# Low rank of two batches on 64 rows of the array each, x A^T in four column strips for four batches

**Profiler page.** The page is one execution under the profiler, slowest core; times in us unless marked ns, Lnnn a source line. Parts: engine busy times, 40 slices in busy tenths (PEclk is TensorE's granted clock), DMA queues, the critical chain, the costliest instruction groups (busy, mean ns, idle before and its releaser), DMA issues.

```text
span 1548.1 us, 29232 instructions
## 1 busy us (share of the span) xinstructions
PE 1532.4 (99%) x8481; PEld 1262.0 (82%) x8481; DVE 875.0 (57%) x1170; ACT 629.9 (41%) x1231; POOL 465.0 (30%) x459
## 2 busy tenths in 40 slices
PE   8899999999999999999999999999999999999998
PEld 7688888888888888888888888888888888888887
DVE  6855555545556555555465565555655655545554
ACT  5534334444344343444343444434434344434342
POOL 4432332323323223223232232232232322323320
PEclk9999999999999999999999999999999999999999
DMA  8545445454454444544544544445445445444442
GB/s 266 159 150 156 141 154 160 142 162 119 149 183 132 149 141 149 161 147 147 167 122 149 180 136 149 130 152 169 139 147 163 134 149 174 136 155 126 148 150 82
DMA packets 119360, 232.99 MB, mean 150 GB/s; under 512 B 17842, under 2 KB 50612, under 8 KB 119348
## 3 DMA queue, kind: packets, MB, share of 16 engines
q1 hardware_dynamic: 118772, 231.81, 47.8%
q10 hardware_dynamic: 576, 1.05, 0.2%
HBM read 164.10 MB, written 68.68 MB: 150 GB/s over the span
## 4 chain that ended last, share of the span: by engine, by line
PE 96%; issue 1%; POOL 1%; SPq 1%; DMA 1%; DVE 0%; ACT 0%; POOLq 0%
PE a_ps L305 44%; PE b_ps L305 22%; PE c_ps L305 11%; PE xa_ps L314 4%; PE out_ps L329 4%; PE out_ps L331 4%; PE out_ps L330 4%; PE a_ps L321 2%; PE b_ps L321 1%; PE c_ps L321 1%; DMA wc_raw<-cond_w_dram 1%; POOL x_sum L860 0%; POOL wc_lo L881 0%; POOL wc_raw L876 0%; POOL x_sum L867 0%
## 5 line engine op out<-in xcount | busy, mean ns | idle before, releaser
L305 PE MATMUL a_ps<-w_parts,x_hi 128*128 128x512 f32 x2016 | 620.6, 389 | 0.0
L305 PEld LDWEIGHTS a_ps<-w_parts,x_hi 128*128 128x128 f32 x2016 | 378.4, 188 | 78.6
L305 PE MATMUL a_ps<-w_parts,x_lo 128*128 128x512 f32 x1008 | 392.1, 389 | 0.0
L305 PE MATMUL b_ps<-w_parts,x_hi 128*128 128x512 f32 x1008 | 315.2, 394 | 0.0
L710 DVE TENSOR_TENSOR x_lo<-x_sum,x_hi 128x512 fp32r<-128x512 f32 x252 | 189.7, 753 | 115.8 <-ACT x_hi L511 115.6
L305 PEld LDWEIGHTS b_ps<-w_parts,x_hi 128*128 128x128 f32 x1008 | 187.3, 188 | 43.7 <-issue 6.3
L305 PEld LDWEIGHTS a_ps<-w_parts,x_lo 128*128 128x128 f32 x1008 | 189.2, 188 | 39.3
L305 PE MATMUL b_ps<-w_parts,x_lo 128*128 128x512 f32 x504 | 196.5, 390 | 0.0
L525 ACT CAST z_parts<-m 128x512 fp32r<-128x512 f32 x128 | 79.6, 622 | 283.5 <-DVE m L727 283.5
L881 POOL TENSOR_TENSOR wc_lo<-wc_raw,wc_hi 128x256 fp32r<-128x256 f32 x64 | 50.2, 784 | 461.2 <-ACT wc_hi L560 461.2
L727 DVE TENSOR_TENSOR m<-c_ps,m 128x512 f32<-128x512 f32 x64 | 44.2, 691 | 214.4 <-PE c_ps L321 214.4
(11 more groups left out here) (83 smaller groups left out, 1878.2 us busy)
## 6 DMA issues: line engine op xcount, KB each, us to landing
b_sel<-b_scratch SPq DMA_DIRECT2D x512, 128.0 KB, 2.7
out_dram<-arena SPq DMA_DIRECT2D x256, 256.0 KB, 2.8
x_raw<-x_t_dram SPq DMA_DIRECT2D x32, 1024.0 KB, 5.7
arena<-x_t_dram SPq DMA_DIRECT2D x31, 1024.0 KB, 5.0
a_sel<-a_t_dram SPq DMA_DIRECT2D x128, 128.0 KB, 4.9
wc_raw<-cond_w_dram SPq DMA_DIRECT2D x128, 64.0 KB, 3.1
arena<-w_t_dram SPq DMA_DIRECT2D x2, 1024.0 KB, 9.3
arena<-w_t_dram ACTq DMA_DIRECT2D x4, 256.0 KB, 5.5
```

What stands on the lines that cost most here:

```text
L305: mm = nc.tensor.matmul(bank[:, :], lhs[s][:, t], w_parts[s][:, v, k, :], start=OPENS[s] and k == 0 and v == 0 and lhs is x_hi, stop=k == ...
```

**Timings so far.**

| what | value |
|---|---|
| time, median of three runs | 1548.58 us (1547.97 to 1548.65) |
| the profiled execution's own time | 1549.94 us |
| span of the profile | 1548.1 us |
| TensorE matmul (PE) busy | 1532.4 us, 99% |
| TensorE weight load (PEld) busy | 1262.0 us, 82% |
| VectorE / ScalarE / GpSimd busy | 875.0 / 629.9 / 465.0 us |
| chain that ended last: PE | 96% |
| low-rank matmuls, mean recorded duration | 389 ns |
| x A^T matmuls, mean recorded duration | 273 and 276 ns |

**Reference program.**

```python
w = L0_cond_weights[itok_B_1_198]
x = x + einsum('bct,bcd->bdt', x, w)
H = einsum('btd,od->bto', x, L1_cond_W)
xa = einsum('btd,brd->btr', x, L1_cond_A[itok_B_0_6])
delta = einsum('btr,bor->bto', xa, L1_cond_Bm[itok_B_0_6])
x = x + H + delta * L1_cond_scalings[itok_B_0_6][:, None, None]
```

**Change tried.** x A^T is computed for two pairs of batches at once, one strip of 32 columns for each of four batches, over all eight blocks of the contraction. The rows of `xa_t` and `b_sel` are shared between the two batches: 64 for each (32 of the high, 32 of the low part). `low_rank` contracts over those 64 rows, and the calls stand in twos, one of each batch, behind the waits of both. `b_sel` is loaded in four DMAs a pair instead of eight. In the first two pairs, the order of the weight parts, of the finals and of GpSimd's work is another, and the warm-up has 13 matmuls instead of 10.

```diff
@@ -62,10 +62,11 @@
         m5 = sb("m5", [P, HALF], F32)
         u2 = sb("u2", [P, HALF], F32)
         z_parts = [sb(f"z_parts{s}", [P, 2, HALF], F32R) for s in range(2)]
-        b_sel = [sb(f"b_sel{j}", [P, O], F32R) for j in range(2)]
+
+        b_sel = sb("b_sel", [P, O], F32R)
 
         a_sel = [[sb(f"a_sel{s}{j}", [P, K, R2], F32) for j in range(2)] for s in range(2)]
-        xa_t = [sb(f"xa_t{j}", [P, P], F32R) for j in range(2)]
+        xa_t = sb("xa_t", [P, P], F32R)
         wc_raw = sb("wc_raw", [P, 2, D], F32)
         wc_hi = sb("wc_hi", [P, 2, D], F32R)
         wc_lo = sb("wc_lo", [P, 2, D], F32R)
@@ -186,8 +187,8 @@
 
             def load_b(adapters, j):
                 rows = b_scratch[bass.ds(adapters[j], 1), :, :, j * HALF:j * HALF + O].rearrange("a r v o -> (a r v) o")
-                for g in range(4):
-                    sp.dma_start(b_sel[j][32 * g:32 * (g + 1), :].bitcast(F32), rows).then_inc(b_sel_loaded[j], 16)
+                for g in range(2 * j, 2 * j + 2):
+                    sp.dma_start(b_sel[32 * g:32 * (g + 1), :].bitcast(F32), rows).then_inc(b_sel_loaded[j], 16)
 
             def held(value):
                 return value if isinstance(value, int) else sp.snap(value)
...
@@ -307,18 +308,21 @@
                                           stop=k == KH - 1 and lhs is x_lo, skip_group_check=True)
                 return mm
 
-            def xa_product(s, slot, done):
-                for kk in range(KH):
-                    for g in range(4):
-                        j, k = g // 2, 2 * kk + g % 2
-                        mm = nc.tensor.matmul(xa_ps[32 * g:32 * (g + 1), s * C:(s + 1) * C], a_sel[s][j][:, k, :],
-                                              x_raw[slot][:, j, k * C:(k + 1) * C],
-                                              start=kk == 0, stop=kk == KH - 1, skip_group_check=True)
-                if done:
-                    mm.then_inc(xa_done, done)
+            def xa_product(pairs):
+
+                for k in range(K):
+                    for s, slot in pairs:
+                        for j in range(2):
+                            g = 2 * j + s
+                            mm = nc.tensor.matmul(xa_ps[32 * g:32 * (g + 1), 0:C], a_sel[s][j][:, k, :],
+                                                  x_raw[slot][:, j, k * C:(k + 1) * C],
+                                                  start=k == 0, stop=k == K - 1, skip_group_check=True)
+                mm.then_inc(xa_done, len(pairs))
 
             def low_rank(bank, j, half):
-                return nc.tensor.matmul(bank[:, :], xa_t[j][:, :], b_sel[j][:, half * HALF:(half + 1) * HALF],
+
+                rows = slice(64 * j, 64 * (j + 1))
+                return nc.tensor.matmul(bank[:, :], xa_t[rows, :], b_sel[rows, half * HALF:(half + 1) * HALF],
                                         start=False, stop=True, skip_group_check=True)
 
             def final(p, c):
@@ -341,26 +345,26 @@
             def warm_up():
 
                 pe.wait_ge(ident_ready, 1)
-                for _ in range(10):
+                for _ in range(13):
                     nc.tensor.matmul(xa_ps[:, 0:P], ident[:, :], ident[:, :], start=True, stop=True)
 
             def first_pair():
 
-                for k in range(KH):
-                    pe.wait_ge(w_lo_ready, k + 1)
-                    if k == 0:
-                        pe.wait_ge(x0_lo_ready, 1)
-                    mm = first_product(a_ps[1], 0, 0, k, True)
-                    if k == KH - 1:
-                        mm.then_inc(first_done, 1)
-                    if k == 0:
-                        pe.wait_ge(x0_lo_ready, 2)
-                    mm = first_product(a_ps[0], 1, 0, k, True)
-                mm.then_inc(first_done, 1)
+                pe.wait_ge(x0_lo_ready, 1)
+                for kk in range(2):
+                    for block in range(2):
+                        for k in (2 * kk, 2 * kk + 1):
+                            if block == 0:
+                                pe.wait_ge(w_lo_ready, k + 1)
+                            elif k == 0:
+                                pe.wait_ge(x0_lo_ready, 2)
+                            mm = first_product(a_ps[1 - block], block, 0, k, True)
+                        if kk == 1:
+                            mm.then_inc(first_done, 1)
                 for s in range(4):
                     pe.wait_ge(x0_loaded[s], 16)
                 pe.wait_ge(a_loaded, 32)
-                xa_product(0, 0, 1)
+                xa_product(((0, 0),))
 
                 pe.wait_ge(x0_lo_ready, 4)
                 for k in range(KH):
@@ -387,13 +391,13 @@
                         mm = first_product(bank, block, 1, k, False)
                     mm.then_inc(first_done, 1)
                 pe.wait_ge(xa_lo_ready, 2)
-                pe.wait_ge(b_sel_loaded[0], 64)
+                pe.wait_ge(b_sel_loaded[0], 32)
+                pe.wait_ge(b_sel_loaded[1], 32)
                 low_rank(c_ps, 0, 0).then_inc(lr11_done, 1)
-                pe.wait_ge(b_sel_loaded[1], 64)
                 low_rank(d_ps, 1, 0)
                 low_rank(a_ps[0], 1, 0)
+                low_rank(b_ps, 0, 1).then_inc(lr12_done, 1)
                 low_rank(a_ps[0], 1, 1).then_inc(lr1_done, 1)
-                low_rank(b_ps, 0, 1).then_inc(lr12_done, 1)
 
             def step(p, slot, nth, second=False):
 
@@ -402,6 +406,8 @@
                     if second:
                         pe.wait_ge(w_lo_ready, {2: 11, 4: 12, 6: 13}.get(s, 10))
                     for k in range(KH):
+                        if second and s == 6 and k == 2:
+                            pe.wait_ge(w_lo_ready, 14)
                         mm = product_step(s, 1 - slot, k)
                         if k == KH - 1:
                             mm.then_inc(prod_done, 1)
@@ -436,13 +442,12 @@
                     pe.wait_ge(xa_lo_ready, 2 * p)
                     pe.wait_ge(a_loaded, 32 * (p + 2))
                     pe.wait_ge(x_loaded[1], 16 * (nth + 1))
-                    xa_product(0, 1, 0)
                     pe.wait_ge(x_loaded[0], 16 * (nth + 2))
-                    xa_product(1, 0, 2)
+                    xa_product(((0, 1), (1, 0)))
                 elif second:
                     pe.wait_ge(a_loaded, 64)
                     pe.wait_ge(x_loaded[0], 16)
-                    xa_product(1, 0, 1)
+                    xa_product(((1, 0),))
                 if second:
                     pe.wait_ge(wc_lo_ready, 1)
                     final(0, Z11)
@@ -456,21 +461,23 @@
 
                 product(3)
                 pe.wait_ge(xa_lo_ready, 2 * p + 2)
-                pe.wait_ge(b_sel_loaded[0], 64 * (p + 1))
+                pe.wait_ge(b_sel_loaded[0], 32 * (p + 1))
+                pe.wait_ge(b_sel_loaded[1], 32 * (p + 1))
+                pe.wait_ge(u2_ready, p + 1)
                 low_rank(c_ps, 0, 0).then_inc(lr11_done, 1)
-
-                pe.wait_ge(u2_ready, p + 1)
-                pe.wait_ge(b_sel_loaded[1], 64 * (p + 1))
                 low_rank(a_bank, 1, 0)
+
                 product(4)
 
                 pe.wait_ge(m5_ready, p + 1)
-                product(5, final_z11)
+                product(5, None if second else final_z11)
+
+                pe.wait_ge(z_sum_ready, 3 * p + 2)
                 low_rank(b_ps, 0, 1).then_inc(lr12_done, 1)
-
-                pe.wait_ge(z_sum_ready, 3 * p + 2)
                 low_rank(a_bank, 1, 1).then_inc(lr1_done, 1)
-                product(6, final_z22)
+                product(6, final_z11 if second else final_z22)
+                if second:
+                    final_z22()
 
             warm_up()
             first_pair()
@@ -549,9 +556,9 @@
                 act.wait_ge(xa_done, p + 1)
                 if not first:
                     act.wait_ge(lr1_done, p)
-                here = slice(odd * C, (odd + 1) * C)
-                nc.scalar.copy(xa_t[0][0:64, :], xa_ps[0:64, here]).then_inc(xa_hi_ready, 1)
-                nc.scalar.copy(xa_t[1][64:128, :], xa_ps[64:128, here]).then_inc(xa_hi_ready, 1)
+                for j in range(2):
+                    here = slice(64 * j + 32 * odd, 64 * j + 32 * odd + 32)
+                    nc.scalar.copy(xa_t[here, :], xa_ps[here, 0:C]).then_inc(xa_hi_ready, 1)
 
             def wc_high(p, first=False):
                 act.wait_ge(wc_eye_added, p + 1)
...
@@ -735,10 +742,11 @@
                                         ALU.subtract).then_inc(z_lo_ready, 1)
 
             def xa_low(p, odd):
-                for j, (here, there) in enumerate(((slice(0, 64), slice(64, 128)), (slice(64, 128), slice(0, 64)))):
+                for j in range(2):
+                    here = slice(64 * j + 32 * odd, 64 * j + 32 * odd + 32)
+                    there = slice(64 * j + 32 - 32 * odd, 64 * j + 64 - 32 * odd)
                     dve.wait_ge(xa_hi_ready, 2 * p + j + 1)
-                    nc.vector.tensor_tensor(xa_t[j][there, :], xa_ps[here, odd * C:(odd + 1) * C],
```

(37 more changed lines are left out.)

**Estimate beforehand.** TensorE, busy for 99% of the span, was taken to bound the kernel; 1548.6 us minus 15 for the twos and 3 at the start gave 1530 us, range 1517 to 1563.

**Effect.** New time over old: 1.0141, so slower.

The changed kernel takes 1570.12 us, median of four runs (1569.95 to 1570.66), beside 1548.62 us before: 21.5 us more, ratio 1.0141 with a 95% interval of 1.0128 to 1.0154.

A forecast was written before the change was run, and what follows sets the result against it.

The forecast's parts named there:

- TensorE bounds the kernel, and only its turns count: Whole kernel: TensorE busy 99% of the span; only turns taken off it, turns put on it and early waits count.
- The two low-rank matmuls of a two run together and save one turn of 0.23 us: Low-rank matmuls in the 63 steps: 126 twos on disjoint array halves each save 0.23 us, at most 28.6 us.
- A change of shape there and back costs 0.20 us at most: Around each two: round trip costs 0.09 plus 0.11 us; taking half the way, 0.12 us gained each, 15 us.
- The strongest way to the other side: At each two: both halves' weights load in the open, losing about 0.2 us, 1571 us; slower overall had chance 0.39.
- x A^T costs the same in the loop and 1 us more in each of the first two pairs: x A^T: still 32 matmuls for two pairs, nothing counted in the loop; 1 us more for each of the first two.
- The start gains 3 us: Start: the 5.1 us wait for the low conditional weights goes, x A^T adds 2 us; about -3 us in all.

**Why the prediction was wrong.**

The kernel was forecast at 1530 us and took 1570.12, 21.5 us more than before instead of 18.6 less. The main cause is the change of the array's shape around each two of low-rank matmuls, from 128 rows to 64 and back: with the low-rank matmuls put back on all 128 rows, and all the rest of the change kept, the kernel took 1545.55 us, 24.6 us less.

- **TensorE bounds the kernel, and only its turns count.** Right: it is busy for 99% of the span before and after, and the loss is in its own rows.
- **The two low-rank matmuls of a two run together and save one turn of 0.23 us, 28.6 us in all.** Right. In the changed kernel both start at the same time; with both forced on the same 64 rows the kernel took 1604.19 us, 34.1 us more; with each two issued twice it took 1600.07 us, only 0.24 us for each of 126 more. The Trainium skill, "TensorE: Matmul & The Clock Gate", Part 3, says that small matmuls on different row groups run concurrently, about 4 ns apart in their starts. The trace agrees, with starts equal to 0.01 us.
- **A change of shape there and back costs 0.20 us at most, and about half of that: 0.12 us gained per two.** This step failed, twice over: the price is 0.41 us, and every two pays all of it. The 0.20 us was read from the edges of x A^T's strips: the later start of the first strip matmul (0.09) and the longer first group after them (0.11; the group it was compared with reads 0.61 us and not 0.62, which changes nothing here). Two parts of the price lie inside the strips' own time: the first round of strips takes 0.14 us where the others take 0.11, with its weights loaded in the open, and the full matmul comes 0.22 us after the last round's start, not 0.11. So even that section pays about 0.34 us. Between single twos the load in the open costs 0.10 (its record lasts 0.18 us, that of a strip's load 0.11) and the wait before the way back another 0.10. And nothing in the rows spoke for half of the price. So a two loses 0.41 - 0.23 = 0.18 us at its edges and 0.20 us by the loop's length (47.44 us before, 48.25 after, four twos in each), 25.7 us in the run. The other 0.02 us lies in the full matmuls right behind a two; its cause is open. The Trainium skill, "TensorEngine Tiling (Array Packing)", Key Properties, states that a change of tiling mode drains TensorE. The trace fits that: the loads of the 64-row weights begin 0.32 us after the last full matmul started, where the next load otherwise begins with it.
- **The strongest way to the other side: the weights of both halves loaded in the open, one after the other at 0.11 us each, on top of the 0.20 us; 0.2 us lost per two, 1571 us.** This came out nearly to the number, but it was given the smaller chance, and the fit is partly luck: the loads of the two halves begin at the same time, so one load in the open is paid on the way in, not two, and the wait before the way back (0.10), which it left out, makes up for the other.
- **x A^T costs the same in the loop and 1 us more in each of the first two pairs.** Right in the loop (2.21 us before and 2.20 after, between the full matmuls on either side); 0.86 us more in the first pair, and in the second the strips' records last 1.94 us together instead of 1.08.
- **The start gains 3 us: 5 for a wait that goes, less 2 for x A^T in the first two pairs.** Near, but partly by luck. With the 128 rows put back the kernel took 3.4 us less than the kernel before (ratio 0.998, interval 0.9971 to 0.999), and in the profiled executions TensorE came to the x A^T of the third pair 4.5 us earlier. The 5.1 us wait for GpSimd did go, but a new one of 2.4 us came, for VectorE. And the granted clock, 0.50 in two stretches of the profiled start before and in one after, is worth about 1.2 us, an estimate from the runs of the kernel before at a higher and a lower mean clock. The prediction named neither.

**What to carry to other kernels.**

Running two half-height matmuls side by side saves one turn, but a shape of the array that differs from its neighbours' costs a fixed price at both edges: here 0.41 us against a saving of 0.23. Count the changes of shape, not the matmuls: a group within one change has to save more turns than the price. Two saved turns only break even here: in the first pair, where five low-rank matmuls in a row need three turns, the gain was about 0.04 us. A third should gain about 0.2 us, an estimate from the 0.24 us that a further two cost in place of two full turns of 0.23; no run tried it. And when the price of a switch is read from an existing section, its edges show only the part outside it; what hides inside (the first load, the wait at the end; here 0.14 of 0.34 us) has to be added, or the price bounded from above as well.

**What the runs showed of the hardware.**

Two 64-row matmuls on different halves run at full overlap: with each two issued twice, the second two starts 0.33 us after the first; with both matmuls of a two on the same half, the second matmul alone starts 0.34 us after the first, the load in the open included both times. Within one shape, loads are made ahead again: the second two of a doubled one begins with records of 0.39 us, as full matmuls have, against 0.49 of the first. Not expected, and not explained: after a change of shape the full matmuls that follow are a little slower for a short time, 0.02 us per two in the changed kernel (0.20 by the loop's length, 0.18 at the edges) and 0.06 with both matmuls on the same half (0.04 more).
